# Wider score products, two more dummy products and an output in two transfers, in an attention and expert block on eight cores

## The chip, the cores and the metric

The kernel runs on the eight cores of one Trainium2 chip, each of which works on its own tokens and never talks to the others. The time is the device time of the slowest core in microseconds (us). Each core has TensorE (matrix products), VectorE, ScalarE, GpSimd, SyncE (here it issues the DMAs) and 16 DMA engines.

## What is computed

The input x has 2 x 1024 tokens of 128 features. With c (2 x 128) and a weight matrix, six modulation vectors are made; then an attention over groups of four tokens and a layer of eight experts each add to x:

```python
x = L0_attn_x
mod = (_silu(L0_c) @ L0_wmod).reshape(L0_c.shape[0], 6, 1, -1)
sa, ca, ga, sb, cb, gb = (mod[:, 0], mod[:, 1], mod[:, 2], mod[:, 3], mod[:, 4], mod[:, 5])
...
h = _layernorm(x, axis=-1) * (1 + ca) + sa
x = x + ga * _L0_attn_ref(h, ...)
h = _layernorm(x, axis=-1) * (1 + cb) + sb
x = x + gb * _L0_ffn_ref(h, ...)
```

In the attention every token looks at the three others of its group (the diagonal is masked), with 8 heads of 16 features:

```python
scores = jnp.einsum('nqhd,nkhd->nhqk', q * scale, k)
diag = jnp.eye(SEG, dtype=bool)
scores = jnp.where(diag[None, None], jnp.finfo(scores.dtype).min, scores)
attn = jax.nn.softmax(scores, axis=-1)
o = jnp.einsum('nhqk,nkhd->nqhd', attn, v).reshape(a * b, SEG, d)
```

The expert layer runs all eight experts on every token and weighs them with two softmaxes over a router's logits. Everything is float32.

## The kernel before

Each core has 256 tokens, in two tiles of 128. One function, `adaln_block`, holds the program of each engine, written out by hand: the order on an engine is the order in the code, and engines wait for each other through semaphores only. A DMA adds 16 to its semaphore when it has landed.

**Loads.** SyncE issues all transfers in one queue (from line 247): x, a first part of the modulation weights, the attention weights (`attn_sb`, which lies in the memory of `act_f`), the rest of the modulation weights (`mod_sb`, in the memory of `silu_g`), output and router weights, and then the eight experts of 768 KB each.

**TensorE, to the expert layer.** The function `warm(n, bank)` (line 377) issues n dummy products of a zero tile `idle` with itself, 128 x 128, into a bank that nobody reads; the dictionary `WARM` says how many stand at which place. The order is:

1. seven dummies ("start"), then two modulation products (line 381), then one dummy ("mod"); then the wait for `attn_in`, the attention weights
2. `joint(1)` (line 399: one of the three products that join two projection matrices), the transposes of the normed x (line 482), `joint(0)`, two bias products (line 403)
3. the products for k and q (line 491), `joint(2)`, a bias product, two modulation products
4. the six score products (line 506): for each of the three other tokens of the group and each tile, the tile of `prod` (q times a rolled k, 128 features x 128 tokens) is the stationary operand and `head_of` the moving one. `head_of` is a 128 x 8 matrix that has a 1 where a feature belongs to a head, so a product sums each head's features and gives 8 columns. The semaphore `scores_up` tells that all are done
5. the product for v (line 511), modulation (line 381), output weights (line 517), four products that begin the residual sum (lines 520, 521), transposes of the probabilities (line 529), one dummy ("pv"), and the six products with the output weights (line 538)
6. four dummies ("x1"), transposes of x1 (line 545), three dummies ("x2"), transposes of the second normed x (line 551), two dummies ("h2").

**The softmax.** VectorE's `softmax_args` takes the peak over the three keys from the score bank in PSUM (line 608) and subtracts it (line 609); ScalarE takes the exponential (line 336); `softmax_probs` sums, inverts and multiplies.

**GpSimd at the start.** It fills `ident`, `head_of` (line 267) and the memory of `pick`, and shapes them with selects (lines 270 to 276); then `rstd_of(0)` (line 263) computes the reciprocal deviations of the first norm as soon as VectorE has the variances.

**The expert layer.** The up products of 16 halves of experts (`up`, `up_split`) and the down products (`down`, `down_last`) alternate on TensorE, with a lag of three; ScalarE's silu and VectorE's multiplication feed the down products. `down_last` (line 392) sums the last expert directly, tile 0 first and then tile 1, with its own semaphore count for each.

**The end.** VectorE's `take_last` (line 692) adds each tile of the last expert into `acc` and adds 1 to `out_done` after each. SyncE waits for both and stores all of `acc`, 128 KB, in one transfer (line 255), then waits for its landing. ScalarE's own last work is the last silu.

Of the kernel before, what the change touches and what calls it, by code (L numbers as in the profile page):

```python
# [31 lines left out]
HEADS = 8  # L32
# [22 lines left out]

LAG = 3
RING = 4

FIRST_SPLIT = 3
HI_AT = {0: 1, 1: 2, 2: 3, 3: 4, 4: 5, 5: 6, 6: 7, 7: 8, 8: 9, 9: 10}  # L60

WARM = {"start": 7, "mod": 1, "pv": 1, "x1": 4, "x2": 3, "h2": 2}

PE_AT = {"cwT": 4, "cwB": 5}

# [5 lines left out]
def adaln_block(nc, xs, attn_w, mod_w, out_rg, experts, out_t):  # L71

    P = 128
    D = attn_w.shape[1] // 5
    TILES = 2
    N = TILES * D
    E, F = experts.shape[0], experts.shape[2] // 3
    HD = D // HEADS
    STEP = N // SEG
    KEYS = SEG - 1  # L80
# [3 lines left out]
    SH = KEYS * TILES * HEADS  # L84
# [4 lines left out]
    with ExitStack() as ctx:  # L89
        def sb(name, shape, dt=F32):  # L90
            return ctx.enter_context(nc.sbuf_tensor(name, shape, dt))
# [12 lines left out]
        out_rg_sb = sb("out_rg_sb", [P, D + 2 * E])  # L104

        ident = sb("ident", [P, P])
        head_of = sb("head_of", [P, HEADS])
        pick_r = sb("pick_r", [2 * E, E, P], F32R)
        minus_half = sb("minus_half", [P, TILES])
        idle = sb("idle", [P, P])  # L110
# [21 lines left out]
        prod = sb("prod", [P, KEYS, N])  # L132
        pv = prod
# [6 lines left out]
        x1 = sb("x1", [P, TILES, D])  # L140
# [15 lines left out]
        h2 = sb("h2", [P, N])  # L156
# [5 lines left out]
        silu_g = sb("silu_g", [P, 2, 2 * N])  # L162
        act_f = sb("act_f", [P, RING, 2 * N])
        part = sb("part", [P, 2, N])
        acc = sb("acc", [P, N])
# [11 lines left out]
        k_ps, q_ps, v_ps, score_ps = e_ps[0], e_ps[1], m_ps[0], m_ps[1]  # L177
# [8 lines left out]
        stored = sem("stored")  # L186

        idle_set, pool_link, consts, dve_link = sem("idle_set"), sem("pool_link"), sem("consts"), sem("dve_link")
# [21 lines left out]
        part_done, acc_done, out_done = sem("part_done"), sem("acc_done"), sem("out_done")  # L210

        def tile(t):
            return slice(t * P, (t + 1) * P)
# [31 lines left out]
        @block.sync  # L245
        def _(sp):
            sp.dma_start(x[:, :], xs).then_inc(x_in, 16)
            sp.dma_start(mod_sb[:, 0:2 * D], mod_w[:, 0:2 * D]).then_inc(mod_a_in, 16)
            sp.dma_start(attn_sb, attn_w).then_inc(attn_in, 16)
            sp.dma_start(mod_sb[:, 2 * D:6 * D], mod_w[:, 2 * D:6 * D]).then_inc(mod_b_in, 16)  # L250
            sp.dma_start(out_rg_sb[:, :], out_rg).then_inc(out_rg_in, 16)
            for e in range(E):
                sp.dma_start(w_raw[:, e, :, :].rearrange("p m f -> p (m f)"), experts[e]).then_inc(w_in[e], 16)
            sp.wait_ge(out_done, TILES)
            sp.dma_start(out_t, acc[:, :]).then_inc(stored, 16)
            sp.wait_ge(stored, 16)

        @block.gpsimd
        def _(pool):
            def rstd_of(i):  # L260

                pool.wait_ge(var_ready, i + 1)
                pool.tensor_tensor(rstd[:, :], var_eps[:, :], minus_half[:, :], ALU.pow).then_inc(rstd_ready, 1)  # L263

            pool.memset(ident[:, :], 0.0).then_inc(pool_link, 1)
            pool.memset(minus_half[:, :], -0.5)
            pool.memset(head_of[:, :], 1.0).then_inc(pool_link, 1)
            pool.memset(pick, 0.0).then_inc(pool_link, 1)
            pool.wait_ge(pool_link, 1)
            pool.affine_select(out=ident[:, :], in_=ident[:, :], compare_op=ALU.not_equal, fill=1.0, base=0,  # L270
                               pattern=[[-1, P]], channel_multiplier=1).then_inc(consts, 1)
            pool.wait_ge(pool_link, 2)
            pool.affine_select(out=head_of[:, :], in_=head_of[:, :], compare_op=ALU.is_ge, fill=0.0, base=0,
                               pattern=[[-HD, HEADS]], channel_multiplier=1).then_inc(pool_link, 1)
            pool.wait_ge(pool_link, 4)
            pool.affine_select(out=head_of[:, :], in_=head_of[:, :], compare_op=ALU.is_ge, fill=0.0, base=HD - 1,
                               pattern=[[HD, HEADS]], channel_multiplier=-1).then_inc(consts, 1)
            rstd_of(0)
            pool.wait_ge(xn_ready, TILES)
            pool.affine_select(out=pick, in_=pick, compare_op=ALU.not_equal, fill=1.0, base=0,  # L280
                               pattern=[[-1, E], [0, P]], channel_multiplier=1).then_inc(pool_link, 1)
            pool.wait_ge(pool_link, 5)
            pool.affine_select(out=pick, in_=pick, compare_op=ALU.not_equal, fill=1.0, base=-E,
                               pattern=[[-1, E], [0, P]], channel_multiplier=1).then_inc(consts, 1)

            pool.wait_ge(q_done, 1)
            pool.wait_ge(k_done, 1)
            pool.wait_ge(k_wrapped, 1)
            pool.tensor_tensor(prod[:, KEYS - 1, :], q[:, :], rolled(k, KEYS), ALU.mult).then_inc(prod_pool, 1)
            rstd_of(1)  # L290

            pool.wait_ge(cw_ready, 1)
            pool.wait_ge(h2_lo_ready, 1)
            for i in range(2 * (E - FIRST_SPLIT)):
                split_low(pool, i)

        @block.scalar
        def _(act):
# [54 lines left out]
            for p in range(PAIRS):  # L353
                if p == PE_AT["cwT"]:

                    act.wait_ge(cwT_up, 1)
                    act.activation(cwT[:, :], m_ps[0][0:2 * E, 0:N], ACT.Copy).then_inc(cwT_ready, 1)
                silu(p)
                i = p - PE_AT["cwB"]
                if 0 <= i < E // 2:  # L360
                    act.wait_ge(cwB_up, i + 1)
                    act.activation(cwB[:, 2 * i:2 * i + 2, :], m_ps[(i + 1) % 2][:, :].rearrange("p (e n) -> p e n", e=2),
                                   ACT.Copy).then_inc(cwB_ready, 1)
                split_to(HI_AT.get(p, 0))
                if p == 1:
                    act.wait_ge(h2_by_dve, 1)
                    act.wait_ge(h2_by_act, 1)
                    act.activation(h2_hi[:, :], h2[:, :], ACT.Copy).then_inc(h2_hi_ready, 1)
                if p == WEIGH_AT + 1:
                    act.wait_ge(h2w_ready, 1)  # L370
                    act.activation(h2w_hi[:, :], h2w[:, :], ACT.Copy).then_inc(h2w_hi_ready, 1)

        @block.tensor
        def _(pe):
# [9 lines left out]
            def down_last(p):  # L384
# [5 lines left out]
                for t in range(TILES):  # L390
                    for c in range(2):
                        last = pe.matmul(last_ps[t], w_raw[:, E - 1, 2, tile(first + c)], act_f[:, p % RING, c * N + t * P:c * N + (t + 1) * P],  # L392
                                         start=p == IN_PARTS and c == 0, stop=p == PAIRS - 1 and c == 1)
# [86 lines left out]
            for t in range(TILES):  # L480
                pe.wait_ge(xn_ready, t + 1)
                last = pe.transpose(xT_ps[:, tile(t)], xn[:, t, :], ident[:, :])
# [16 lines left out]
            for s in range(KEYS):  # L499
                if s < KEYS - 1:  # L500
                    pe.wait_ge(prod_done, s + 1)
                else:
                    pe.wait_ge(prod_pool, 1)
                for t in range(TILES):
                    at = (s * TILES + t) * HEADS
                    last = pe.matmul(score_ps[:, at:at + HEADS], prod[:, s, tile(t)], head_of[:, :], start=True, stop=True)  # L506
            last.then_inc(scores_up, 1)

            pe.wait_ge(a_ready, 3)
# [13 lines left out]
            for s in range(KEYS):  # L523
# [4 lines left out]
                for t in range(TILES):  # L528
                    last = pe.transpose(probs_ps[s][:, tile(t)], probs_rep[:, s, t, :], ident[:, :])
# [5 lines left out]
            for s in range(KEYS):  # L535
                pe.wait_ge(pv_done, s + 1)
                for t in range(TILES):
                    last = pe.matmul(proj_ps[t][:, 0:D], pv[:, s, tile(t)], out_wT[:, :], start=False, stop=s == KEYS - 1)  # L538
# [5 lines left out]
            for t in range(TILES):  # L544
                last = pe.transpose(x1T_ps[:, tile(t)], x1[:, t, :], ident[:, :])
# [9 lines left out]
            for p in range(PAIRS + LAG):  # L555
# [5 lines left out]
                if 0 <= i < E // 2:  # L561
# [5 lines left out]
                    for c in range(2):  # L567
                        last = pe.matmul(m_ps[(i + 1) % 2][:, c * N:(c + 1) * N], pick_r[:, 2 * i + c, :], cwT[:, :], start=True, stop=True)  # L568
# [5 lines left out]
                if p == PE_AT["cwT"]:  # L574
                    pe.wait_ge(cw_ready, 1)
                    for t in range(TILES):
                        last = pe.transpose(m_ps[0][0:2 * E, tile(t)], cw_parts[:, t, :].bitcast(F32), ident[:, :])
# [3 lines left out]
        def _(dve):  # L581
# [22 lines left out]
                dve.tensor_scalar(var_eps[:, :], moments[:, :, 1], LN_EPS, None, ALU.add).then_inc(var_ready, 1)  # L604

            def softmax_args():
                by_key = score_ps[:, 0:SH].rearrange("p (s a) -> p s a", s=KEYS)
                then(dve.tensor_reduce(peak[:, :], by_key.rearrange("p s a -> p a s"), AX.X, ALU.max))
                dve.tensor_tensor(s_arg[:, :].rearrange("p (s a) -> p s a", s=KEYS), by_key,
                                  peak[:, :].unsqueeze(1).to_broadcast([P, KEYS, TH]), ALU.subtract).then_inc(arg_ready, 1)  # L610
# [55 lines left out]
            def times(p):  # L666
                dve.wait_ge(u_up, p + 1)
                dve.wait_ge(silu_done, p + 1)
                if p >= RING:
                    dve.wait_ge(down_up, p + 1 - RING)  # L670
# [81 lines left out]
            for t in range(TILES):  # L752
                dve.wait_ge(x1_ready, t + 1)
                last = dve.tensor_scalar(xn[:, t, :], x1[:, t, :], moments[:, t, 0:1], None, ALU.subtract)
# [81 lines left out]
```

## Time and profile before

| | us |
|---|---|
| median of three timed runs | 69.93 |
| lowest and highest of them | 69.47, 70.13 |
| time of the profiled execution | 69.41 |
| span of its slowest core (core 7) | 67.7 |
| spans of all its cores | 64.0 to 67.7 |
| busy on core 7: TensorE products | 61.4 (91%) |
| VectorE, ScalarE, GpSimd | 33.1, 25.2, 19.1 |

The span runs from a core's first instruction to its last; what the time has beyond it lies around the program. PE is TensorE's matrix products, PEld its weight loads, DVE VectorE, ACT ScalarE, POOL GpSimd, SPq the queue of SyncE. An f32 product of the kernel leaves two MATMUL records and two LDWEIGHTS records in the trace, so x12 is six products. TensorE's clock has two levels, 2.4 and 1.2 GHz, told as the granted share 1.0 and 0.5.

### The profile page before, as it was taken

What the parts mean: (1) busy time and instruction counts of PE and PEld (TensorE: products, weight loads), DVE (VectorE), ACT (ScalarE), POOL (GpSimd) and SP (SyncE); (2) the same over time, 40 slices, a digit from 0 to 9 for tenths busy, and PEclk for the clock granted to TensorE, in tenths of its full rate; (3) what the DMA queues carried; (4) which work ended last, traced back from release to release, by engine and by line L of the source; (5) the groups of instructions that cost most, each with busy time, mean ns of one, the idle gap of its engine ahead of it and who ended that gap; (6) DMA issues with size and microseconds to landing.
All of it is one profiled execution on the core that took longest, in us unless ns stands there. A gap on an engine that the chain in (4) does not pass through costs nothing.

```text
span 67.7 us, 1047 instructions; the slowest of 8 cores (64.0 to 67.7 us)
## 1 busy us (share of the span) xinstructions
PE 61.4 (91%) x366; PEld 55.6 (82%) x366; DVE 33.1 (49%) x106; ACT 25.2 (37%) x50; POOL 19.1 (28%) x26
## 2 busy tenths in 40 slices
PE   3983899599999899999999999999999999999950
PEld 3971888699998798888886978989999999999930
DVE  0054045956346538789007541740690952637540
ACT  5210515047402263863068663656553023303000
POOL 6525802100004000002999937154730000000000
PEclk9999757975799999999999999999999999999999
DMA  0968999999999982000000000000000000000002
GB/s 0 194 158 234 330 338 269 305 334 320 349 370 356 358 274 94 0 0 0 0 0 0 0 0 10 0 0 0 5 0 0 0 0 10 0 0 0 0 0 77
DMA packets 2021, 7.42 MB, mean 110 GB/s; under 512 B 224, under 2 KB 736, under 8 KB 2016
## 3 DMA queue, kind: packets, MB, share of 16 engines
q1 hardware_dynamic: 2016, 7.35, 34.7%
q8 instruction: 3, 0.05, 0.3%
q14 instruction: 2, 0.02, 0.1%
HBM read 7.22 MB, written 0.13 MB: 109 GB/s over the span
## 4 chain that ended last, share of the span: by engine, by line
PE 81%; DMA 8%; DVE 4%; SPq 1%; issue 1%; POOL 1%; DVEq 0%
PE e L407 19%; PE g L407 8%; DMA act_f<-attn_w 8%; PE u L407 8%; PE g L414 4%; PE u L413 4%; PE u L412 4%; PE u L414 4%; PE g L413 4%; PE g L412 3%; PE m L392 3%; PE e L491 3%; PE m L568 3%; PE m L506 2%; PE e L538 2%; DVE prod L728 1%
## 5 line engine op out<-in xcount | busy, mean ns | idle before, releaser
L671 DVE TENSOR_TENSOR act_f<-silu_g,u 128x512 f32<-128x512 f32 x16 | 11.0, 686 | 14.7 <-PE u L414 10.7
L241 POOL TENSOR_TENSOR w_lo<-w_raw,w_hi 128x512 fp32r<-128x512 f32 x10 | 12.8, 1307 | 15.1 <-DVE h_lo L783 10.1
L313 ACT ACTIVATE silu_g<-g 128x512 f32<-128x512 f32 x16 | 9.5, 594 | 15.0 <-PE g L414 11.7
L407 PE MATMUL e<-act_f,w_raw 128*128 128x256 f32 x56 | 14.6, 386 | 0.0
L407 PEld LDWEIGHTS e<-act_f,w_raw 128*128 128x128 f32 x56 | 9.8, 190 | 1.4
L412 PE MATMUL g<-h_hi,w_lo 128*128 128x256 f32 x20 | 7.5, 374 | 0.0
L407 PE MATMUL g<-h,w_raw 128*128 128x256 f32 x24 | 6.2, 382 | 0.1
L407 PE MATMUL u<-h,w_raw 128*128 128x256 f32 x24 | 6.2, 382 | 0.0
L306 ACT ACTIVATE w_hi<-w_raw 128x512 fp32r<-128x512 f32 x10 | 6.2, 621 | 0.0
L414 PE MATMUL g<-h_lo,w_hi 128*128 128x256 f32 x20 | 5.7, 284 | 0.0
L413 PE MATMUL g<-h_hi,w_hi 128*128 128x256 f32 x20 | 5.6, 282 | 0.0
L377 PE MATMUL u<-idle 128*128 128x128 f32 x20 | 4.3, 383 | 1.1 <-DVE idle L695 1.1
L407 PEld LDWEIGHTS g<-h,w_raw 128*128 128x128 f32 x24 | 4.4, 190 | 0.8 <-ACT h L352 0.3
L407 PEld LDWEIGHTS u<-h,w_raw 128*128 128x128 f32 x24 | 4.5, 190 | 0.6
L377 PEld LDWEIGHTS u<-idle 128*128 128x128 f32 x20 | 3.9, 291 | 1.1 <-DVE idle L695 1.1
L677 DVE SCALAR_TENSOR_TENSOR part<-e,mods,cwB 128x256 f32<-128x256 f32 x7 | 3.4, 480 | 2.6 <-PE e L407 2.3
L413 PE MATMUL u<-h_hi,w_hi 128*128 128x256 f32 x16 | 4.5, 283 | 0.0
L412 PE MATMUL u<-h_hi,w_lo 128*128 128x256 f32 x16 | 4.5, 283 | 0.0
L414 PE MATMUL u<-h_lo,w_hi 128*128 128x256 f32 x16 | 4.5, 282 | 0.0
L263 POOL TENSOR_TENSOR rstd<-var_eps,minus_half 128x2 f32<-128x2 f32 x2 | 1.4, 700 | 10.8 <-DVE var_eps L604 10.8
L412 PEld LDWEIGHTS g<-h_hi,w_lo 128*128 128x128 f32 x20 | 3.8, 190 | 0.3
L413 PEld LDWEIGHTS g<-h_hi,w_hi 128*128 128x128 f32 x20 | 3.8, 189 | 0.3
(151 smaller groups left out, 100.8 us busy)
## 6 DMA issues: line engine op xcount, KB each, us to landing
w_raw<-experts SPq DMA_DIRECT2D x8, 768.0 KB, 14.1
act_f<-attn_w SPq DMA_DIRECT2D x1, 320.0 KB, 5.3
silu_g<-mod_w SPq DMA_DIRECT2D x1, 256.0 KB, 5.9
x<-xs SPq DMA_DIRECT2D x1, 132.0 KB, 2.8
silu_g<-mod_w SPq DMA_DIRECT2D x1, 128.0 KB, 2.6
out_t<-acc SPq DMA_DIRECT2D x1, 128.0 KB, 1.7
out_rg_sb<-out_rg SPq DMA_DIRECT2D x1, 72.0 KB, 5.6
```

Of the source, the lines that this page charges most:

```text
L241: eng.tensor_tensor(w_lo[:, e, m, :], w_raw[:, e + FIRST_SPLIT, m, :], w_hi[:, e, m, :].bitcast(F32), ALU.subtract).then_inc(w_lo_done, 1)
L306: act.activation(w_hi[:, e, m, :], w_raw[:, e + FIRST_SPLIT, m, :], ACT.Copy).then_inc(w_hi_done, 1)
L313: act.activation(silu_g[:, p % 2, :], g_ps[p % 2][:, :], ACT.Silu).then_inc(silu_done, 1)
L377: pe.matmul(bank[:, 0:P], idle[:, :], idle[:, :], start=True, stop=True)
L392: last = pe.matmul(last_ps[t], w_raw[:, E - 1, 2, tile(first + c)], act_f[:, p % RING, c * N + t * P:c * N + (t + 1) * P], start=p == IN_P ...
L407: return pe.matmul(out, w_raw[:, e, m, tile(chunk)], moving, start=first, stop=end)
L412: pe.matmul(out, w_lo[:, e - FIRST_SPLIT, m, tile(chunk)], hi[:, :], start=True, stop=False)
L413: pe.matmul(out, w_hi[:, e - FIRST_SPLIT, m, tile(chunk)], hi[:, :], start=False, stop=False)
L414: return pe.matmul(out, w_hi[:, e - FIRST_SPLIT, m, tile(chunk)], lo[:, :], start=False, stop=True)
L491: pe.matmul(out[:, 0:N], a_qkv[:, tile(i)], hT[:, :], start=True, stop=True).then_inc(up_sem, 1)
L671: dve.tensor_tensor(act_f[:, p % RING, :], silu_g[:, p % 2, :], u_ps[p % 2][:, :], ALU.mult).then_inc(act_done, 1)
L677: dve.scalar_tensor_tensor(out=part[:, e % 2, :], in0=e_ps[e % 2][:, 0:N], scalar=mod(GB), in1=cwB[:, e, :], op0=ALU.mult, op1=ALU.mult).t ...
```

## The change

Three edits. The moving operand of the score products becomes 80 columns wide: each head's column stands ten times side by side, and the softmax reads every tenth column of the score bank. The dummies "mod", between the first modulation products and the wait for the attention weights, become three instead of one. The output leaves in two transfers of 64 KB: SyncE stores tile 0 when `out_done` is 1, ScalarE stores tile 1 when it is 2, and SyncE waits for both landings.

```diff
+SPREAD = 10
...
-WARM = {"start": 7, "mod": 1, "pv": 1, "x1": 4, "x2": 3, "h2": 2}
+WARM = {"start": 7, "mod": 3, "pv": 1, "x1": 4, "x2": 3, "h2": 2}
...
-        head_of = sb("head_of", [P, HEADS])
+        head_of = sb("head_of", [P, HEADS * SPREAD])
...
-            sp.wait_ge(out_done, TILES)
-            sp.dma_start(out_t, acc[:, :]).then_inc(stored, 16)
-            sp.wait_ge(stored, 16)
+            sp.wait_ge(out_done, 1)
+            sp.dma_start(out_t[:, tile(0)], acc[:, tile(0)]).then_inc(stored, 16)
+            sp.wait_ge(stored, 32)
...
             pool.affine_select(out=head_of[:, :], in_=head_of[:, :], compare_op=ALU.is_ge, fill=0.0, base=0,
-                               pattern=[[-HD, HEADS]], channel_multiplier=1).then_inc(pool_link, 1)
+                               pattern=[[-HD, HEADS], [0, SPREAD]], channel_multiplier=1).then_inc(pool_link, 1)
             pool.wait_ge(pool_link, 4)
             pool.affine_select(out=head_of[:, :], in_=head_of[:, :], compare_op=ALU.is_ge, fill=0.0, base=HD - 1,
-                               pattern=[[HD, HEADS]], channel_multiplier=-1).then_inc(consts, 1)
+                               pattern=[[HD, HEADS], [0, SPREAD]], channel_multiplier=-1).then_inc(consts, 1)
...
+            act.wait_ge(out_done, 2)
+            act.dma_start(out_t[:, tile(1)], acc[:, tile(1)]).then_inc(stored, 16)
...
                 for t in range(TILES):
-                    at = (s * TILES + t) * HEADS
-                    last = pe.matmul(score_ps[:, at:at + HEADS], prod[:, s, tile(t)], head_of[:, :], start=True, stop=True)
+                    at = (s * TILES + t) * HEADS * SPREAD
+                    last = pe.matmul(score_ps[:, at:at + HEADS * SPREAD], prod[:, s, tile(t)], head_of[:, :], start=True, stop=True)
...
-                by_key = score_ps[:, 0:SH].rearrange("p (s a) -> p s a", s=KEYS)
+                by_key = score_ps[:, 0:SH * SPREAD].rearrange("p (s a r) -> p s a r", s=KEYS, r=SPREAD)[:, :, :, 0]
```

## Rows read from the trace of the kernel before

**Rows 1.** Page of core 7: granted clock in 40 slices, chain of waits by engine

```profile
PEclk9999757975799999999999999999999999999999
...
PE 81%; DMA 8%; DVE 4%; SPq 1%; issue 1%; POOL 1%; DVEq 0%
```

**Rows 2.** All cores: span and mean granted clock

```profile
core 0: 66.0 us, clock 0.974
core 1: 65.2 us, clock 0.974
core 2: 64.5 us, clock 1.000
core 3: 66.1 us, clock 0.974
core 4: 65.5 us, clock 0.974
core 5: 65.9 us, clock 0.974
core 6: 64.0 us, clock 1.000
core 7: 67.7 us, clock 0.950
```

**Rows 3.** Core 7 in windows: TensorE busy, granted clock, DMA share, GB/s

```profile
7.00:8.00 1.00, 0.96 (x7) 0.83 1.00 322
...
11.00:12.00 1.00, 0.83 (x7) 0.96 1.08 320
...
14.00:15.00 1.00, 1.00 (x7) 0.74 1.04 338
```

**Rows 4.** Timeline of core 7, TensorE: start, length; idle before in brackets

```profile
7.04 0.49 PE L399 MATMUL g<-act_f 128*128 128x128 f32 x2 [1.44 <-DMA act_f<-attn_w]
...
12.53 1.48 PE L506 MATMUL m<-head_of,prod 128*128 128x8 f32 x12 [0.70 <-DVE prod L728]
```

**Rows 5.** Core 3 in windows, columns as in rows 3

```profile
13.00:14.00 1.00, 1.00 (x8) 0.64 1.01 344
```

**Rows 6.** Timeline of core 6, TensorE

```profile
6.30 0.49 PE L399 MATMUL g<-act_f 128*128 128x128 f32 x2 [0.75 <-DMA act_f<-attn_w]
```

**Rows 7.** Timeline of core 3, TensorE

```profile
7.05 0.49 PE L399 MATMUL g<-act_f 128*128 128x128 f32 x2 [0.87 <-DMA act_f<-attn_w]
```

**Rows 8.** Timeline of core 1, TensorE

```profile
6.15 0.49 PE L399 MATMUL g<-act_f 128*128 128x128 f32 x2 [0.41 <-DMA act_f<-attn_w]
```

**Rows 9.** Timeline of core 7: dummies at the start and later

```profile
1.11 3.31 PE L377 MATMUL u<-idle 128*128 128x128 f32 x14 [1.11 <-DVE idle L695]
...
19.97 1.06 PE L377 MATMUL m<-idle 128*128 128x128 f32 x8
```

**Rows 10.** Groups of core 7 by line and shape: busy us, mean ns of one

```profile
L377 PE MATMUL m<-idle 128*128 128x128 f32 x16 | 2.3, 275 | 0.0
...
L506 PE MATMUL m<-head_of,prod 128*128 128x8 f32 x12 | 1.5, 255 | 0.7 <-DVE prod L728 0.7
```

**Rows 11.** Timeline of core 7: GpSimd's selects and next work; softmax's first operation

```profile
2.00 0.28 POOL L270 TENSOR_SCALAR_AFFINE_SELECT ident<-ident 128x128 f32<-128x128 f32 x1
...
2.25 0.18 POOL L273 TENSOR_SCALAR_AFFINE_SELECT head_of<-head_of 128x8 f32<-128x8 f32 x1
...
4.63 0.70 POOL L263 TENSOR_TENSOR rstd<-var_eps,minus_half 128x2 f32<-128x2 f32 x1 [1.94 <-DVE var_eps L604]
...
14.04 0.21 DVE L608 TENSOR_REDUCE peak<-m 128x16 f32<-128x48 f32 x1 [0.34 <-PE m L506]
```

**Rows 12.** The end of core 7: timeline; GB/s in tenths of a us from 64; landing

```profile
64.82 0.73 DVE L692 SCALAR_TENSOR_TENSOR acc<-m,mods,acc 128x128 f32<-128x128 f32 x2 [0.46 <-PE m L392]
65.58 0.35 SPq L255 DMA_DIRECT2D out_t<-acc  x1
...
GB/s 0 0 0 0 0 0 0 0 0 0 0 0 0 0 0 0 0 0 0 0 0 0 0 20 215 317 369 277 92 21 0 0 0 0 0 0 0 0 0 0
...
out_t<-acc SPq DMA_DIRECT2D x1, 128.0 KB, 1.7
```

## The prediction

> **What bounds the kernel now.** I read the page of the slowest core first. Its chain of waits is 81% TensorE [rows 1]: TensorE works almost without a break from about 7 us to the end, so time can come only from TensorE's rate, from the wait for the attention weights ahead of it, or from the tail after its last product. The clock line of the same page shows the rate: twice in the first 18 us the granted clock falls to half, and from slice 11 on it stays full [rows 1].
>
> Next, the view of all cores. Core 6 never falls (mean clock 1.000) and spans 64.0 us; cores 1 and 3 have one fall (0.974); core 7, which sets the time, has two (0.950) and spans 67.7 [rows 2]. The one-microsecond windows of core 7 place its falls: the first begins between 7 and 8 us and is over by 11 to 12, the second begins between 14 and 15 [rows 3]. Those are the two levels, 2.4 and 1.2 GHz.
>
> What did TensorE do before each? Before the first it had issued four modulation products and one dummy, and then waited 1.44 us for the DMA of the attention weights [rows 4]. Before the second it ran the six score products (12 records: each f32 product leaves two), which stream only 8 columns each, after 0.70 us of waiting for their data [rows 4]. So I read the falls as answers to little work in the array, though the engine is marked busy through the score products. Six of the eight cores have a mean clock below 1, and on core 3 the one fall begins between 13 and 14 us, later than its scores, as the second does on core 7 [rows 2, 5]. Cores 2 and 6 run the same scores and stay at full clock [rows 2]: whether a fall comes seems to hang on how the thin stretch lies against something that differs by core.
>
> What does a fall cost? I count from the start of the first product on the attention weights to the end of the span, which removes the DMA's jitter:
> - core 6, no fall: 64.0 - 6.30 = 57.7 us [rows 2, 6]
> - core 3, one fall: 66.1 - 7.05 = 59.05; core 1: 65.2 - 6.15 = 59.05; so one fall costs about 1.4 [rows 2, 7, 8]
> - core 7, two falls: 67.7 - 7.04 = 60.65; so its two cost 2.95 together, the first about 1.55 and the second about 1.4 [rows 2, 4].
>
> **The change, part by part.**
>
> *Ten columns per head in the score products.* The count of products stays at six; each streams 80 columns instead of 8. The twelve records with 8 columns cover 1.48 us, and eight records of 128-column dummies cover 1.06 [rows 4, 9]: 0.12 and 0.13 us each. So even 8-column products go at the pace of the weight load, whose 128 columns are the same, and the moving columns hide beside it. What stays is the end of the last product: a record with 8 columns takes 255 ns and one with 128 takes 275 [rows 10], which for 80 gives about 12 ns; no row has 80 columns. Bounds: 0 and, if each of 12 records grew by the whole 20 ns, +0.24. I take +0.03, near the first, since the spacing is equal at both ends. VectorE now reads the scores from PSUM with a step of ten: the two operations on 48 elements (the row has one, 0.21 us [rows 11]) can cost nothing more or, at worst, a doubling, +0.4; the same element count and the fixed part of so short an operation speak for 0, which I take. GpSimd fills and selects 80 columns instead of 8: the 8-column select takes 0.18 us against 0.28 for 128 columns [rows 11]; three operations add at most 0.3 and GpSimd then sits idle 1.94 us before its next work [rows 11], which hides it.
>
> *Two more dummies before the attention weights.* A dummy costs 3.31/7 = 0.47 us at the start (that duration is half clock; the page's 1.00 there is not measured by an event) and 1.06/4 = 0.26 later [rows 9]. Two cost 0.5 to 0.95 us. The wait that covers them is 1.44 us on core 7 and 0.87 on core 3 [rows 4, 7], so there they cost nothing. The thinnest cover that I found is core 1's, 0.41 us [rows 8]: there the delay could be 0.1 to 0.5 us; but core 1 has its weights 0.9 us earlier than cores 3 and 7 and does not set the time. Behind the dummies in TensorE's queue stand joint(1) and the transposes, and ScalarE's copy waits for those; on core 1 all would be late by that much. On the slowest core: 0.
>
> *What the two do together.* The fall after the wait loses its cause: the stretch before it now holds three dummies instead of one. The fall after the scores loses its cause: the products stream 80 columns, much closer to the 128 of the products after which no fall follows (core 7 from 18 us on [rows 1]). I expect both gone: -2.95 us. What is then late next: the landing of the attention weights, 7.04 and 7.05 on the two latest cores, plus core 6's 57.7. That is 64.7 us on cores 3 and 7 alike.
>
> A rule from the Trainium skill speaks against half of this: its page "TensorE: Matmul & The Clock Gate", section "Why this matters for your kernels", says that the clock is kept by avoiding long idle gaps between bursts of products. By it the score stretch, with no gap over 0.70 us on core 7 [rows 4], would not have fallen at all, and more columns would mend nothing. The trace disagrees: it fell there on core 7 and on core 3, and six of eight cores fell somewhere [rows 2, 3, 5]. By the rule only the 1.44 us wait could be mended.
>
> *The output in two halves.* Now one transfer of 128 KB is issued at 65.58, 0.03 us after the second of two VectorE operations ends; it takes 1.7 us to land, and its packets move only in about 0.6 us of that, 66.4 to 67.0 [rows 12]. Afterwards the first half leaves when the first operation is done (half of 0.73 earlier), and the second, 64 KB, leaves at the same 65.6, from ScalarE, which has nothing behind it. The last landing then has half the bytes behind it: half of 0.6 us, at best -0.3. Packets of half the size may take more than half the time, so I take -0.15. Bounds: -0.3, and +0.35 if ScalarE's first issue costs one more issue of SyncE's length (0.35 [rows 12]); no row shows a transfer issued by ScalarE. SyncE waits for both landings; the later decides.
>
> The Trainium skill, page "DMA: Bandwidth & Descriptors", section "Issuing engines are not separate DMA queues", says that a second issuing engine saves only the time of the issue; that would make this part 0 here (the issue of the last half is not earlier), and the sum 0.15 higher.
>
> **The sum.** The profiled execution took 69.41 us for a span of 67.7, so 1.7 lie outside the span. 67.7 - 2.95 + 0.03 - 0.15 = 64.6, and with 1.7 it is 66.3 us. The three timed runs have a median of 69.93, 0.5 above the profiled one. I carry that surplus over: 66.8 us.
>
> **The rivals.**
> - *One fall stays on the slowest core.* Either the weights land later than the 7.05 seen and three dummies don't fill the wait, or the 80-column scores are still too thin in the worst position. For: eight cores draw a position each and the slowest counts; six of eight fell after the scores. Against: 80 columns are ten times as much. Time: 66.8 + 1.4 = 68.2.
> - *Extra columns do not count for the clock* (what counts is products, or gaps, as in the page's rule), and the dummies move the first fall elsewhere instead of removing it. For: TensorE is already marked busy in the score stretch. Against: it fell there and not among the 128-column products. Time: 69.9 - 0.15 + 0.03, about 69.8: no change.
> - *Slower: the added TensorE work is paid and buys no clock.* Place: the wait ahead of joint(1). If the dummies run at half clock (0.95 us for two) and the weights land early, as on core 1 with 0.41 us of cover, everything behind is late by 0.5 us. Scores at half clock add about 0.1, since there the last product's tail doubles. Time: 69.9 + 0.6 = 70.5. It decides only if both falls stay and the core that sets the time has a wait under about 0.8 us; cores 3 and 7 have 0.87 and 1.44 [rows 4, 7].
>
> **How the numbers follow.** Both falls gone 0.74 (66.8), one stays 0.15 (68.2), no gain 0.07 (69.8), slower 0.04 (70.5). The likeliest case's own range: 66.3 - 0.3 + 0.2 of missing surplus, so 66.1, up to 67.4 if PSUM's step and ScalarE's issue cost their bounds in part. Eight in ten is reached by taking in most of the case with one fall: 66.1 to 68.4. A measurement of this kernel can tell about 1%, 0.7 us, from no change. Faster by more: the first two cases, 0.89. Within: 0.07. Slower: 0.04.
>
> **What would show it.** Right: mean granted clock 1.000 on nearly all cores and no half-clock slice after 7 us; product of the attention weights to end of span 57.6 on every core; the core with the latest landing is the slowest; score records of about 0.12 us spacing; the wait ahead of joint(1) on the late cores shorter by 0.5 to 0.9 but still there; a second output issue from ScalarE at once after the last VectorE operation, and about 2.0 us or less from there to the end of the span against 2.1 before. Wrong: a fall after the scores at mean clock 0.974, which would sink the step "80 columns are enough"; no wait left on the slowest core; ScalarE's transfer landing later than 1.7 us after its issue.

## The result, and the profile after

| | before | after |
|---|---|---|
| median, us (4 runs each) | 69.70 | 66.99 |
| lowest and highest | 69.06, 70.13 | 66.45, 68.21 |
| profiled execution | 69.41 | 68.21 |
| span of its slowest core | 67.7 | 66.5 |

The ratio of after to before is 0.967 (95% interval 0.957 to 0.978): faster by about 3%. The forecast was 66.8 us. The ratios here and below leave out slow executions, in most of which one die runs over 1% behind the other, and for the kernel before these are often the executions with the most falls of the clock, so a ratio can lie closer to 1 than the medians beside it. The profiled execution of the changed kernel is its slowest of four, and so shows what is left.

All its cores, span and mean granted clock, against [rows 2]:

```profile
core 0: 64.2 us, clock 1.000
core 1: 64.2 us, clock 0.997
core 2: 64.5 us, clock 1.000
core 3: 64.1 us, clock 1.000
core 4: 63.5 us, clock 0.999
core 5: 64.1 us, clock 1.000
core 6: 65.7 us, clock 1.000
core 7: 66.5 us, clock 0.974
```

Six of eight cores lie between 63.5 and 64.5; before, six of eight had a fall (a stretch in which the granted clock goes from full to half). Core 7 still has one. Core 6 is 1.2 us over the rest with a mean clock of 1.000, which no view of the clock explains. The page's clock line of core 7, and its chain by engine, against [rows 1]:

```profile
PEclk9999856999999999999999999999999999999999
...
PE 78%; DMA 9%; DVE 5%; SPq 1%; issue 1%; POOL 1%; DVEq 0%
```

TensorE's windows on core 7 (columns as in [rows 3]):

```profile
7.00:8.00 1.00, 0.16 (x1) 0.87 0.98 310
8.00:9.00 1.00, 1.00 (x5) 0.50 0.96 326
11.00:12.00 1.00, 1.00 (x8) 0.92 0.88 283
14.00:15.00 1.00, 1.00 (x9) 1.00 1.02 326
```

The fall that begins between 7 and 8 us is still there; the one between 14 and 15 is gone. TensorE's timelines tell why, first core 7, against [rows 4] (the scores are now line 510):

```profile
4.96 0.83 PE L381 MATMUL u<-idle 128*128 128x128 f32 x6
...
7.84 0.80 PE L403 MATMUL g<-act_f 128*128 128x128 f32 x2 [2.05 <-DMA act_f<-attn_w]
...
12.88 1.89 PE L510 MATMUL m<-head_of,prod 128*128 128x80 f32 x12 [0.32 <-DVE prod L732]
```

In this execution the attention weights came at 7.8 us; in the one profiled before, no core had them after 7.05. Three dummies filled 0.83 us and left 2.05 us of waiting, longer than the 1.44 in [rows 4], and the clock fell at the end of it (0.87 between 7 and 8 us is a fall at about 7.7). Core 6 at the same place:

```profile
5.99 1.49 PE L381 MATMUL u<-idle 128*128 128x128 f32 x6
7.26 0.75 PE L403 MATMUL g<-act_f 128*128 128x128 f32 x2
...
8.66 1.06 PE L407 MATMUL m<-x,act_f 128*128 128x128 f32 x4
```

Three dummies in 1.49 us and four records in 1.06 are half-clock durations (at full clock the same rows take 0.83 and 0.61), and they last until about 10 us. I read this as a clock that had not yet risen from its level at the start. The view says 1.00 in these windows too, and the trace of this core holds no event of the clock: **a stretch before the first event of the clock is told as full clock, whatever it was.** I call this a late rise. It is the one cause of lost time that the prediction did not have.

The end of core 7, against [rows 12], the timeline and then the landings:

```profile
63.75 0.73 DVE L696 SCALAR_TENSOR_TENSOR acc<-m,mods,acc 128x128 f32<-128x128 f32 x2 [0.46 <-PE m L396]
64.13 0.35 SPq L256 DMA_DIRECT2D out_t<-acc  x1
64.51 0.37 ACTq L375 DMA_DIRECT2D out_t<-acc  x1
```

```profile
out_t<-acc SPq DMA_DIRECT2D x1, 64.0 KB, 1.6
out_t<-acc ACTq DMA_DIRECT2D x1, 64.0 KB, 1.6
```

The last issue (ACTq is the queue of ScalarE) is 2.0 us ahead of the end of the span (66.5 - 64.51); before it was 2.1 (67.7 - 65.58).

### The profile page after: what moved, and what is told of

It reads as the page before. It is cut to its first block, busy times and chain, and to the rows that moved or that the text cites. A ratio compares the mean times of both kernels' runs of the same rounds, so it can differ in the third digit from the quotient of the medians.

```text
span 66.5 us, 1056 instructions; the slowest of 8 cores (63.5 to 66.5 us)
## 1 busy us (share of the span) xinstructions
PE 60.2 (91%) x370; PEld 54.3 (82%) x370; DVE 34.3 (52%) x106; ACT 25.1 (38%) x50; POOL 19.4 (29%) x26
## 4 chain that ended last, share of the span: by engine, by line
PE 78%; DMA 9%; DVE 5%; SPq 1%; issue 1%; POOL 1%; DVEq 0%
PE e L411 19%; DMA act_f<-attn_w 9%; PE g L411 8%; PE u L411 8%; PE u L416 4%; PE g L418 4%; PE g L416 4%; PE u L417 4%; PE g L417 3%; PE u L418 3%; PE m L396 3%; PE m L572 3%; PE e L495 2%; DVE prod L732 2%; PE e L542 2%; PE m L510 2%
## 5 line engine op out<-in xcount | busy, mean ns | idle before, releaser
L381 PE MATMUL u<-idle 128*128 128x128 f32 x24 | 4.8, 367 | 1.1 <-DVE idle L699 1.1
L381 PEld LDWEIGHTS u<-idle 128*128 128x128 f32 x24 | 4.4, 275 | 1.1 <-DVE idle L699 1.1
L689 DVE TENSOR_TENSOR acc<-acc,part 128x256 f32<-128x256 f32 x7 | 4.7, 670 | 0.2
```

The source lines that it names most:

```text
L381: pe.matmul(bank[:, 0:P], idle[:, :], idle[:, :], start=True, stop=True)
L689: dve.tensor_tensor(acc[:, :], acc[:, :], part[:, e % 2, :], ALU.add).then_inc(acc_done, 1)
```

## The experiments

In what follows "from weights to end" is the time from the start of the first product on the attention weights to the end of the span, as in the prediction: 57.7 us on core 6 before. A fall is counted from a core's mean clock: about 0.975 is one, 0.95 two. The comparison runs are executions of the kernel before, taken beside each group of experiments. Over all comparison runs, 32 executions of the kernel before (256 spans of a core) had one or two falls on 141 cores, 55%.

### Each part alone

The wide scores alone (`head_of` of 80 columns, one dummy, one output transfer):

```diff
+SPREAD = 10
 WARM = {"start": 7, "mod": 1, "pv": 1, "x1": 4, "x2": 3, "h2": 2}
```

> Theory (a thin stream of columns makes the clock fall): the falls that begin within about 3 us after the scores are gone on every core, 0 of 8, where the kernel before has them on 6 of 8. A fall that begins just after the wait for the attention weights may stay, on a core that waits over about 1.3 us. From the first product on these weights to the end of the span about 57.7 us on a core with neither. Time 67.5, ratio 0.97. Rival (columns do not count, the dummies alone do it): scores still followed by falls on most cores, 59.0 us from those weights to the end, time 69.5, ratio 1.00.

Measured: 67.64 us against 69.25 (ratio 0.977, 0.973 to 0.981). Falls on 2 of 32 cores, and on none of the profiled execution: the rival is out. The time is near the forecast 67.5, but only in part by falls that stayed: in all four executions the slowest core is at 65.5 to 66.1, in two of them with no fall on it. Core 1 of the profiled one, with a mean clock of 1.000, shows what it is; its TensorE timeline:

```profile
5.39 0.64 PE L379 MATMUL u<-idle 128*128 128x128 f32 x2
6.86 0.80 PE L401 MATMUL g<-act_f 128*128 128x128 f32 x2 [0.84 <-DMA act_f<-attn_w]
...
8.30 1.06 PE L405 MATMUL m<-x,act_f 128*128 128x128 f32 x4
...
11.20 0.61 PE L383 MATMUL g<-c_silu,silu_g 128*128 128x128 f32 x4
```

Its dummy takes 0.64 us, its four records at 8.30 take 1.06, and only at 11.2 does it have the full-clock 0.61. By these durations this core had no full clock before about 10 us, and it needs 59.0 us from weights to end (65.9 - 6.86). A late rise costs as much as a fall, and it needs something else than wide scores.

The length of the wait alone does not decide on the other fall. Core 3 of the same execution, with one dummy, waited as long as core 7 did before [rows 4] and spans 64.6 at a mean clock of 1.000:

```profile
7.12 0.49 PE L401 MATMUL g<-act_f 128*128 128x128 f32 x2 [1.44 <-DMA act_f<-attn_w]
```

The dummies alone:

```diff
-WARM = {"start": 7, "mod": 1, "pv": 1, "x1": 4, "x2": 3, "h2": 2}
+WARM = {"start": 7, "mod": 3, "pv": 1, "x1": 4, "x2": 3, "h2": 2}
```

> Theory: falls after the scores stay on most cores (59.0 to 59.3 us from the product on the attention weights to the end), no core has two falls unless its weights come after 7.5 us. Time 68.7, ratio 0.985. Rival (the dummies alone do it): no falls after the scores, 57.7 us, time 66.8, ratio 0.96.

Measured: 67.94 against 69.25 (0.982, 0.977 to 0.986). All cores of the profiled execution:

```profile
core 0: 64.3 us, clock 1.000
core 1: 64.6 us, clock 1.000
core 2: 66.1 us, clock 0.974
core 3: 65.9 us, clock 0.974
...
core 6: 65.8 us, clock 0.974
core 7: 64.9 us, clock 0.974
```

One fall on 16 of 32 cores, never two, and all four that fell here began theirs after the scores; in no execution was the slowest span over 66.2. So the dummies leave the fall after the scores and remove what came on top of it. The forecast 68.7 gave them too little: 0.8 us too slow. Before, 20 of 32 executions had a slowest core at 67.2 us or more with a mean clock of 0.975, one fall only. A core with one fall and weights at 7 us would end at 7.05 + 59.05 = 66.1 [rows 7]. That the missing 1.1 to 1.7 us are a late rise is argued from sizes and counts, not shown; I did not see one and a fall on the same core in a trace of the kernel before. The counts: of the 132 core spans with one fall, 91 are at 66.4 or less, 41 at 67.1 or more and none between, which looks like a step and not like weights that land at scattered times. With the 11 spans of 65.2 to 66.0 that have no fall, 52 of 256 spans look like a late rise; in the runs with three dummies (this one, the whole change, and the same with 16 columns) 3 of 192 do.

The output alone: the diff's two transfers in the kernel before, nothing else.

> Theory: falls as in the kernel before; from the last issue of an output transfer to the end of the span 2.0 us instead of 2.12, so a gain of 0.12 us, ratio 0.998, within the noise. Rival (the output halves carry a good part of the gain): ratio below 0.99.

Measured: 69.27 against 69.25, no difference to be told. From weights to end 57.5 us on the cores at full clock, and 1.99 us from the last issue to the end: 0.13 us where 0.12 was forecast, and nothing more.

### How wide the scores must be

```diff
-SPREAD = 10
+SPREAD = 2
```

> The whole change, but with 16 columns for a score product instead of 80. Theory: 16 columns are still thin beside 128, so falls after the scores come back on about half of the cores, with 59 us there, and the time is 68.0, ratio 0.98. Rival (any widening or the dummies do it): no such falls, time 66.9, ratio 0.965.

Measured: 66.01 against 69.25 (0.955, 0.950 to 0.959), with a fall on 1 of 32 cores. These numbers sank my theory that 16 columns are still thin. I ran it again beside the whole change, with more rounds:

> The whole change once more, as the partner of the next run on one chip. Theory (what is left is the landing of the attention weights and a late rise of the clock): time 66.5, no fall after the scores on more than 1 core in 16; the slowest core is one whose weights land after 7 us or whose products still run at half clock after 7.5 us.

> The whole change with 16 columns per score product. Theory (80 columns buy nothing over 16 once the falls are gone, and cost next to nothing): within 0.3 us of the partner at 80 columns, with a fall on about 1 core in 16. Rival (the ten-wide scores cost time themselves): 0.5 us or more faster than the partner, and the stretch from the first product on the attention weights to the end shorter by that on cores at full clock.

| columns per score product | time, us | ratio (interval) | cores with a fall |
|---|---|---|---|
| 80 | 66.23 | 0.980 (0.975 to 0.984) | 0 of 48 |
| 16 | 66.55 | 0.980 (0.968 to 0.992) | 4 of 48 |

Over both kernels' comparison runs, 80 columns had 1 fall in 80 cores and 16 columns 5 in 80; at 8 columns with three dummies (the dummies alone) it was 16 in 32. The median is 0.3 us in favour of 80 columns here, and in the first runs of each it was 1.0 in favour of 16 (66.99 and 66.01), so the time does not tell them apart; nearly all of the gain is there at twice the width. Whether the rest of the width makes it steadier is not shown: 1 and 5 of 80 are too few to tell apart. The forecasts of both runs held in time and falls; the one on the slowest core is taken up under "Earlier attention weights".

### More dummies

```diff
-WARM = {"start": 7, "mod": 3, "pv": 1, "x1": 4, "x2": 3, "h2": 2}
+WARM = {"start": 7, "mod": 5, "pv": 1, "x1": 4, "x2": 3, "h2": 2}
```

> The whole change with five dummies ahead of the attention weights instead of three. Theory (three already fill the wait on most cores, so two more only delay, by 0.5 us at full and 0.9 at half clock): no core waits for the weights, no fall and no late rise, and the time is 66.9. Rival (late rise and the fall in the wait still decide the slowest core): steadier and faster, 66.0.

Measured: 66.50 (0.975, 0.961 to 0.989), slowest spans 64.4 to 64.8, no fall on 32 cores. It lies between theory (66.9) and rival (66.0), and is not clear of the whole change in other runs (66.23 and 66.99). The theory had no core waiting; in the profiled execution four still waited for the weights, up to 0.99 us, and none rose late. What the dummies cost is paid there on cores that do not set the time.

### Earlier attention weights

What is left is mostly the landing of the attention weights: in the profiled execution of the whole change's second set, all eight cores are at full clock, and the slowest, core 0 at 64.4, has the latest landing, 6.94 us (the forecast had it after 7). The dummies are close behind, though: on core 1, at 64.3, the weights had landed at 5.95, and the product on them waited behind the dummies until 7.07.

```profile
7.07 0.39 PE L403 MATMUL g<-act_f 128*128 128x128 f32 x2
```

I tried to bring the weights sooner. First, the later transfers held back:

```diff
             sp.dma_start(attn_sb, attn_w).then_inc(attn_in, 16)
+            sp.wait_ge(attn_in, 16)
             sp.dma_start(mod_sb[:, 2 * D:6 * D], mod_w[:, 2 * D:6 * D]).then_inc(mod_b_in, 16)
```

> The whole change, and SyncE waits for the attention weights to land before it issues the later transfers. Theory (the weights land late because the later transfers share the DMA engines): they land at about 5 us instead of 6 to 7.8, the first product on them starts right after the dummies at 6.0 to 6.4 on every core, and the time is 65.3. Rival (their own transfer is the bound): landing moves under 0.4 us, time 66.5 or more, with the experts later for nothing.

> As the run before, but with one dummy ahead of the attention weights instead of three. Theory: with no wait left the two dummies only delay, by 0.5 to 0.9 us, so 64.6. Rival (the dummies earn their place by making the clock rise early, wait or not): slower than the run before.

Measured: 71.51 us (1.059, 1.054 to 1.063) with three dummies and 71.29 with one (1.052, 1.035 to 1.068). The part that was meant worked: the product on the weights starts at 6.05 to 6.6 us on all cores with three dummies, and as early as 5.3 with one. The forecasts of 65.3 and 64.6 us missed all the same. Cores 6 and 7 of the run with three dummies are at 63.4 and 63.7. Its last four cores:

```profile
core 4: 69.5 us, clock 0.891
core 5: 69.4 us, clock 0.890
core 6: 63.4 us, clock 1.000
core 7: 63.7 us, clock 1.000
```

and the windows of core 4:

```profile
28.00:29.00 1.00, 1.00 (x6) 1.00 0.43 178
29.00:30.00 1.00, 1.00 (x6) 0.82 0.10 43
30.00:60.00 30.00, 30.00 (x168) 0.81 0.00 1
```

From 29 us to the end the granted clock is 0.81, neither of the two levels seen so far. It hides what the second run was for; on the cores without it the spans are 63.0 to 63.9 with one dummy and 63.4 to 63.9 with three, so the 0.5 to 0.9 us forecast for two dummies less are not there, and neither is the rival's loss. Is it that eight cores without falls are too busy together, or the moved transfers? The kernel before with only the hold, falls and thin scores kept:

> The kernel before, and SyncE waits for the attention weights before it issues the later transfers; score products, dummies and output as before. Theory D (it is the moved expert transfers that bring the clock of 0.81): 0.81 from about 29 us on several cores, mean clock 0.87 to 0.89, time 73. Theory P (it is the density of all cores' products without falls): no 0.81, falls after the scores as before, time 68.5.

Measured: 72.61 us against 69.39; in the profiled execution four cores are at 0.888 to 0.893 and four are not. The windows of core 7:

```profile
28.00:29.00 1.00, 1.00 (x5) 0.83 0.80 320
30.00:60.00 30.00, 30.00 (x167) 0.81 0.00 1
```

So theory P is out and the hold brings it, with or without the change, in 15 of 15 executions of three kernels, and it was in none of any kernel without the hold. Why later transfers do so (the rest of the modulation weights are issued at 5.9 us instead of 2.2, and the experts behind them) was not found; nothing was tried between. What the traces show beside it: the last expert lands at 29.1 to 31.5 us with the hold and at 26.8 to 28.4 in the kernels before and after, and the 0.81 begins at 28.1 to 29.8. Between 26 and 28 us the DMA engines of core 7 are busy for a share of 0.98 with the hold, and of 0.04 in the kernel before (the number ahead of the GB/s):

```profile
26.00:28.00 2.00, 2.00 (x11) 1.00 0.98 344
...
26.00:28.00 2.00, 2.00 (x11) 1.00 0.04 15
```

That can't be the whole of it, as cores 6 and 7 of the first run with the hold got their last expert at 30.9 and kept the full clock.

Second, no hold, but the transfer issued by ScalarE as its first act:

```diff
-            sp.dma_start(attn_sb, attn_w).then_inc(attn_in, 16)
...
+            act.dma_start(attn_sb, attn_w).then_inc(attn_in, 16)
             act.preload_act_table(ACT.Exp)
```

> The whole change, with the transfer of the attention weights issued by ScalarE as its first act instead of by SyncE as its third transfer; nothing waits for it. Theory (the landing of these weights starts the chain on the slowest core): it lands about 0.8 us earlier, at 5 to 6.5, the time is 65.9, or no less than 66.2 where the three dummies then set the start. Rival A (it only takes the DMA engines from the modulation weights, whose products come first): those start later than 5 us and the time is 66.5 or more. Rival B (cores that are busier at the same time bring the clock of 0.81 of the run with the held transfers): several cores at 0.89 mean clock and 71 us.

Measured: 68.44 against 69.39 (1.002, 0.982 to 1.022), 1.5 to 2.2 us slower than the whole change. On no core is the mean clock under 0.997, so rival B is out. The weights landed at 4.1 to 5.6 us, as the theory had it. ScalarE and then TensorE on core 0:

```profile
5.18 0.20 ACT L322 ACTIVATE c_exp<-x 128x1 f32<-128x1 f32 x1 [2.66 <-DMA x<-xs]
...
6.20 1.23 PE L385 MATMUL g<-c_silu,silu_g 128*128 128x128 f32 x4 [1.74 <-DVE c_silu L710]
7.22 1.49 PE L381 MATMUL u<-idle 128*128 128x128 f32 x6
8.50 0.63 PE L403 MATMUL g<-act_f 128*128 128x128 f32 x2
```

This is rival A, but by another transfer than it named. The modulation products start at 6.20 here, and at 4.86 to 6.27 over all cores, instead of 4.26 to 4.97. What they wait for on core 0 is `c_silu`, which VectorE makes from c, and c comes with x: x now shares the DMA engines with the attention weights and lands at 5.16 us (3.8 to 5.2 over all cores, 2.9 to 3.9 after the change). TensorE takes its work in order, so the wait moved ahead of the modulation products, and the dummies behind it became a pure cost, on core 0 at half clock. None of the three beats the change, and none was pursued.

### The part of the gain that no edit explains

Core 4 of the run with only the wide scores takes 57.5 us from weights to end (63.8 - 6.34), 0.2 less than 57.7, though its scores are longer: VectorE's peak begins 5.63 us after the first product on the weights (11.97 - 6.34) instead of 5.57. The difference comes in the split experts, where a product is 17 ns shorter at two places of each pair. A wider `head_of` moves all later buffers by 288 bytes in each partition. So, the kernel before with:

```diff
         head_of = sb("head_of", [P, HEADS])
+        pad = sb("pad", [P, 9 * HEADS])
```

> The kernel before with 72 unused f32 columns allocated behind head_of, so that every later buffer lies where it lies in the changed kernel; no instruction is added or changed. Theory (the move of the buffers shortens the products of the split experts, 17 ns at two places of each pair, in the run with only the wide scores): from the first product on the attention weights to the end 57.4 us on a core at full clock instead of 57.67; the time within the noise, ratio 0.996. Rival (the gain comes with the wide scores in another way): 57.67 as before.

TensorE on core 1 and the view of all cores:

```profile
6.47 0.49 PE L400 MATMUL g<-act_f 128*128 128x128 f32 x2 [0.67 <-DMA act_f<-attn_w]
```

```profile
core 1: 63.9 us, clock 1.000
core 2: 65.2 us, clock 0.974
core 3: 65.3 us, clock 0.974
core 4: 64.0 us, clock 1.000
```

63.9 - 6.47 = 57.4 us against 57.7: the theory holds. The time, 67.82 against 68.98, has a ratio of 0.999 (0.972 to 1.026); it cannot show 0.3 us. Falls came on 15 of 32 cores, about as before, so it is not the moved buffers that took the falls away in the run with the wide scores. With 16 columns (a move of 32 bytes) the same shortening is there, so the size of the move is not what counts.

## Why the prediction was right, and where it was not

**Right: what sets the time.** It is TensorE's clock in the first 18 us. Falls went from 55% of the cores to 1 in 32 and then 0 in 48, and the time with them.

**Right: columns count.** The step "the fall after the scores loses its cause" is shown by the two runs with one part each: 2 of 32 against 16 of 32. I thought 80 columns necessary; 16 do most of it.

The Trainium skill, page "TensorE: Matmul & The Clock Gate", section "Why this matters for your kernels", puts such drops down to idle gaps between bursts. The traces agree in kind where a fall came with the wait for the weights (1.44 us idle before, 2.05 after), though the same 1.44 us brought none with the wide scores; they disagree for the fall after the scores, which came on core 7 before with no gap over 0.70 us beside it and went away with more columns.

**Missed: the late rise.** The step by which core 7 has two falls that cost 2.95 together and both go took the profiled execution for the usual one. In most executions of the kernel before, the slowest core has one recorded fall and a span of 67.2 or more. The clue was at hand: I read the half-clock 0.47 us of the first dummies [rows 9] and wrote that the view's 1.00 there is not an event, but did not ask when each core rose. The dummies' worth seems to lie mostly there, and not in the fall that I gave them for: with wide scores and one dummy, falls came on 2 of 32 cores, and 6 more spans of 65.2 us or more had none. That the number came out is luck in this part: a late rise costs much the same as the first fall did.

**Half right: "the fall after the wait loses its cause".** With weights at 7.84 us the three dummies leave 2.05, and a fall comes: from weights to end 66.5 - 7.84 = 58.7 against 57.3 on core 2, 1.4 us more. This is the first rival, at 68.21 us where it had 68.2. It came in one of four executions; in the next six in none.

**Right, but dearer than I took: the cover of the dummies.** On the very slowest cores they cost nothing. On core 0 after, the weights landed at 5.8 (issued at 1.69, 4.1 us) and the product on them began at 6.42 behind the dummies, 0.6 us late; the core ends at 64.2 all the same, below the latest ones. In the second set core 1 was 1.1 us late in this way and ended within 0.1 us of the slowest, so the cover is nearly used up.

**The readings.** The prediction says that TensorE had issued four modulation products before the first fall; the four are records, and so two products. Nothing in the sum rests on it.

**The terms of the sum.** Score products: +0.03 taken, +0.06 measured at VectorE's peak; the mean of a record is now 283 ns, more than the 275 of 128 columns, but ten of the twelve take 275, and only the first and the fifth, behind waits for `prod`, take 308 and 337. Between records that wait for nothing the step is 0.11 us before and after, so the step by which the moving columns hide beside the weight load held. The groups of core 7 by shape, against [rows 10]:

```profile
L381 PE MATMUL m<-idle 128*128 128x128 f32 x16 | 2.3, 275 | 0.0
L510 PE MATMUL m<-head_of,prod 128*128 128x80 f32 x12 | 1.8, 283 | 0.4 <-DVE prod L732 0.3
```

PSUM's step of ten: 0 taken; the peak operation is 0.21 us as in [rows 11]. Output: -0.15 taken, -0.13 measured. By the rule of the Trainium skill, page "DMA: Bandwidth & Descriptors", section "Issuing engines are not separate DMA queues", a second issuing engine alone would have given 0 here; the 0.13 may come of the last transfer's half size and not of its queue, but no run split the two. Moved buffers: not seen, -0.29. The sum from weights to end is 57.67 + 0.06 - 0.13 - 0.29 = 57.3, which is what cores 1, 2 and 3 show (57.3); I had 57.55.

**The surplus of 0.5 us** that I carried over from profile to median was for the wrong reason: time outside the span was 1.7 to 1.8 us in every execution of the kernels before and after, and what varies is the slowest core. Without the surplus the forecast is 66.3, and that is where the change lies when nothing goes wrong: eight of its ten executions are at 66.14 to 66.61. The two others are 68.21, with the fall on core 7, and 67.39, with a core at 65.7 and a mean clock of 1.000, which looks like a late rise (no trace of it was kept). They lift the median of the first four to 66.99. So the closeness of 66.8 to 66.99 is luck: a surplus for a wrong reason stood in for two executions with an accident of the clock, and the 0.29 us of the moved buffers was not seen.

## What to carry to other kernels

A product with few columns can cost more in clock than it saves in work: where products of 8 and of 128 columns follow each other at the same pace, as here, widen the moving operand with columns that nobody reads (here +0.06 us against falls of 1.4). Ask of each core when its clock rose and not only when it fell, by the duration of equal products, since a view of the granted clock may say 1.00 where it has no event. And where eight cores each draw their luck and the slowest counts, judge a version by its counts over all cores and runs; one profile is one draw.

## What the runs showed of the hardware that I had not expected

- A granted clock of 0.81 on two to eight cores, from 28 to 30 us to the end where a profile shows it, in 15 of 15 executions of the three kernels in which SyncE held the later transfers until the attention weights had landed, and in none of the others, whose eight cores are just as busy. The Trainium skill's page "TensorE: Matmul & The Clock Gate", section "Seeing it yourself", tells of such a share (13/16) as a current limit that takes a whole die once three of its cores run dense products. The share agrees; the extent does not, as cores 6 and 7 stayed at 1.000 beside 4 and 5 of their die, and nor does the condition, as all eight cores of the other kernels ran such products at 1.000.
- Buffers moved by 32 or 288 bytes in each partition shortened the products of the expert layer by about 0.29 us in all, at 17 ns each time.
- Score products of 16 columns instead of 8 made falls rare, with three dummies in both: 5 of 80 cores against 16 of 32.
